# Run marks kept in one buffer over two graph convolutions, and four output slots in two later layers

## The chip, the cores and the metric

One core of one Trainium2 chip runs the whole program. The metric is device time in microseconds, from the first to the last instruction of the slowest (here the only) core. Five engines work side by side and meet at semaphores: PE (TensorE, matmuls), DVE (VectorE), ACT (ScalarE), POOL (GpSimd) and SP (SyncE, which here only issues DMAs and waits). Loads and stores of whole blocks are issued by SP, gathers and scatters of rows (indirect DMAs) by POOL. All of them run on the same 16 DMA engines.

## The reference

Four layers of a graph network over 50000 nodes of 128 features and 25000 edges sorted by destination. Each layer normalises its input, applies ReLU, calls one network and adds the result:

```python
edge_index = jnp.stack([src, dst])
h = jnp.maximum(_layernorm(x, axis=-1), 0.0)
x = x + _L0_gnn_ref(h, edge_index, ...)   # two convolutions, relu between them
h = jnp.maximum(_layernorm(x, axis=-1), 0.0)
x = x + _L1_gnn_ref(h, edge_index, edge_attr_50, ...)
h = jnp.maximum(_layernorm(x, axis=-1), 0.0)
x = x + _L2_gnn_ref(h, edge_index, edge_attr_128, ...)
h = jnp.maximum(_layernorm(x, axis=-1), 0.0)
x = x + _L3_gnn_ref(h, edge_attr_128, edge_index, ...)

def _sage_conv(x, src, dst, Wl, Wr, b, n_nodes):
    msgs = x[src]
    agg = jax.ops.segment_sum(msgs, dst, num_segments=n_nodes)
    cnt = jax.ops.segment_sum(jnp.ones((src.shape[0],), x.dtype), dst, num_segments=n_nodes)
    agg = agg / jnp.maximum(cnt, 1.0)[:, None]
    return agg @ Wl + x @ Wr + b
```

The part that matters here is the sum over the edges of one destination. Edges are sorted, so the edges of one destination are a run, and a running sum that restarts where a run starts gives the sum at the run's last edge.

## The kernel before

**Tiling.** Edges are padded to 25088 and cut into 49 groups (`NG`) of 512 (`ROWS`, that is 128 partitions by `J` = 4); nodes are padded to 98 groups (`NB`). Each layer is a phase: one block in which all engines run their own program, with a barrier at the end. The phases, in order of time, are setup, counting, sorting, `first_convolution`, `second_convolution`, `first_layer`, `second_layer`, `scores`, `softmax_by_source` and `third_layer`.

**The order of the work.** Each engine's program in a phase is written by `ring_loop(eng, steps, slots, stages)`. Every stage is a pair (lag, function); in step u the function works on group u minus lag, and the stages run in the order in which the list has them. `slots` is how many buffers rotate, and also how many steps one turn of the hardware loop holds; `half` runs a stage written for two buffers in a ring of four. So the order within a step is written by hand, and an instruction that waits holds up all that stands behind it on its engine, on SP as well.

**Run marks.** `same_dst` in DRAM holds one bf16 mark per edge: 1 if it has the same destination as the edge before it. `mask_row(g)` reads the 512 marks of group g and spreads them to all 128 partitions. DVE's `scan` multiplies the running sum by the mark and adds the next message (`tensor_tensor_scan`, lines 925, 1202). Both convolutions hold the marks in a tile `c1_mask` or `c2_mask` of two slots, so SP loads them once in each phase (lines 850, 1132), and before each load it waits with `wait_on_sync(sp, scanned, g - 1)` until the scan two groups back has freed the slot. In the second convolution this wait stands first in `load`, ahead of the loads of `yo` (own rows), `yn` (node rows), `xo` and `xn`, and of the six stores of `store`. POOL's `add_bias` (lines 1181, 1186) adds a bias to `xo` and `xn` as soon as they have landed, DVE adds them to the products (1210, 1217), and `node_sum` (1251) adds two SBUF tiles `hn` and `x1n`.

**Second layer.** SP's step is `load`, `load_x`, `store_attr`, `store`, `store_turned` (line 1855). `load` waits in its third place for the scan of this very step, so `store`, which sends the result rows `x3` (1839), comes after it. DVE's `add` (1916) may overwrite `x3` only when its store two groups back has landed. DVE's `factors` writes `ot`, the output rows (1935), two slots; it waits until POOL's scatter of two groups back (`written`, line 1876) has landed. POOL does four gathers (236) and four scatters (1876) per group. ACT writes both index tiles (1959, 1965). PE's step is `multiply` (2055, 2056), `pre` (2044 to 2046), `turn` (228) and two more.

**Third layer.** DVE's step is `finish`, `message`, `scan`. `finish` adds a bias to `vx` (2615) and writes the output rows `o` (2621, two slots), for which it waits on the scatter of two groups back; `message` (2592) multiplies two SBUF tiles. POOL does four scatters (2578) per group and nothing else.

Of the kernel before, what the change touches and what calls it, by code (L numbers as in the profile page):

```python
# [13 lines left out]
P = 128  # L14
D = 128
J = 4
# [58 lines left out]
def gnn_kernel(nc, ins, out, n_nodes, n_edges):  # L75
# [11 lines left out]
    with ExitStack() as ctx:  # L87
# [703 lines left out]
        def first_convolution():  # L791
# [5 lines left out]
            mask_landed = sem2("c1_mask_landed")  # L797
# [24 lines left out]
            with ExitStack() as phase:  # L822
# [6 lines left out]
                mask = tile("mask", [P, 2, ROWS], BF16)  # L829
# [14 lines left out]
                with nc.Block() as block:  # L844
                    @block.sync
                    def _(sp):
                        def load_mask(g, k, s, first):
                            if not first:
                                wait_on_sync(sp, scanned, g - 1)
                            sp.dma_start(mask[:, s, :], mask_row(g)).then_inc(mask_landed[s], 16)  # L850
# [20 lines left out]
                        ring_loop(sp, NG, 4, [(1, load_x), (3, half(load_mask)), (6, half(store_y)), (2, store_x)])  # L871
# [18 lines left out]
                    def _(dve):  # L890
# [24 lines left out]
                        def scan(g, k, s, first):  # L915
                            dve.wait_ge(src_turned, g + 1)
                            dve.wait_ge(mask_landed[s], 16 * (k + 1))
                            if not first:
                                dve.wait_ge(y_mm, g - 1)
                            if first and g == 0:  # L920
                                start = 0.0
                            else:
                                dve.wait_ge(scanned, g)
                                start = sums[:, 1 - s, ROWS - 1:ROWS]
                            dve.tensor_tensor_scan(sums[:, s, :], mask[:, s, :], psum[s][:, :], start, ALU.mult,
# [25 lines left out]
                        ring_loop(dve, NG, 4, [(3, factors), (3, normalise), (4, half(scan)), (2, measure), (5, half(evict))])  # L951
# [110 lines left out]
        def second_convolution():  # L1062
# [4 lines left out]
            mask_landed = sem2("c2_mask_landed")  # L1067
# [30 lines left out]
            with ExitStack() as phase:  # L1098
# [5 lines left out]
                mask = tile("mask", [P, 2, ROWS], BF16)  # L1104
# [21 lines left out]
                with nc.Block() as block:  # L1126
                    @block.sync
                    def _(sp):
                        def load(g, k, s, first):
                            if not first:  # L1130
                                wait_on_sync(sp, scanned, g - 1)
                            sp.dma_start(mask[:, s, :], mask_row(g)).then_inc(mask_landed[s], 16)
# [58 lines left out]
                    def _(dve):  # L1191
                        def scan(g, k, s, first):
                            dve.wait_ge(src_turned, g + 1)
                            dve.wait_ge(mask_landed[s], 16 * (k + 1))
# [7 lines left out]
                            dve.tensor_tensor_scan(sums[:, s, :], mask[:, s, :], psum[s][:, :], start, ALU.mult,  # L1202
# [531 lines left out]
        def second_layer():  # L1734
# [36 lines left out]
            written = sem2("l2_written")  # L1771
# [5 lines left out]
            with ExitStack() as phase:  # L1777
# [8 lines left out]
                out_idx = tile("out_idx", [P, 2, J], U32)  # L1786
# [15 lines left out]
                ot = tile("ot", [P, 2, J, D])  # L1802
# [8 lines left out]
                with nc.Block() as block:  # L1811
                    @block.sync
                    def _(sp):
# [41 lines left out]
                        ring_loop(sp, NG, 2, [(1, load), (3, load_x), (3, store_attr), (5, store), (7, store_turned)])  # L1855
# [7 lines left out]
                    def _(pool):  # L1863
# [14 lines left out]
                        ring_loop(pool, NG, 2, [(1, fetch), (6, write)])  # L1878
                        for n, sm in enumerate(written):
                            pool.wait_ge(sm, 16 * J * uses(NG, 2, n))  # L1880

                    @block.vector
                    def _(dve):
# [37 lines left out]
                        def factors(g, k, s, first):  # L1921
                            dve.wait_ge(std_ready, g + 1)
                            if not first:
                                dve.wait_ge(h_done, g - 1)
                            dve.reciprocal(scale[:, s, :], std[:, s, :]).then_inc(scale_done, 1)
                            dve.wait_ge(scale_done, 2 * g + 1)
                            dve.tensor_tensor(scale[:, s, :], scale[:, s, :],
# [3 lines left out]
                            dve.scalar_tensor_tensor(shift[:, s, :], means(stats[:, s]), -1.0, scale[:, s, :], ALU.mult,  # L1931
# [3 lines left out]
                            dve.tensor_tensor(ot[:, s], x3[:, s], across(rows["L3_gnn_bout"][:, :]), ALU.add  # L1935
# [757 lines left out]
```

## Time and profile before

| | us |
|---|---|
| median of 3 runs | 3819.0 (3807.01 to 3821.93) |
| the profiled execution | 3813.46 |
| its span, first to last instruction | 3811.7 |
| first convolution, 535 to 1042 | 507 |
| second convolution, 1042 to 1570 | 528 |
| first layer, 1575 to 2260 | 685 |
| second layer, 2260 to 2865 | 605 |
| third layer, 3505 to 3811 | 306 |

The phases follow one another with a barrier between, so what one of them gains or loses goes straight into the span. Within a phase the busy shares of the engines, what each waits for, and the distance from one group to the next say what binds it. The rows come below, in numbered groups.

### The profile page before, as it was taken

How to read it: one execution, taken by the hardware profiler on the slowest of the kernel's cores; microseconds unless marked ns; L12 is line 12 of the kernel's file. 1: busy time of each engine (PE TensorE's matmuls, PEld its weight loads, DVE VectorE, ACT ScalarE, POOL GpSimd, SP SyncE). 2: the span in 40 equal slices, each digit the busy share in tenths (PEclk: the TensorE clock that was granted, in tenths of full speed). 3: DMA queues.
4: the chain of work that ended last, by engine and by line, in shares of the span. 5: the costliest groups of instructions: out<-in, count | busy, mean ns of one | idle time of the engine just before them, and what ended most of it. 6: DMA issues, size and time to landing. Idle time of an engine off the chain costs nothing. (4 is left out here: it accounts for less than half of the span.)

```text
span 3811.7 us, 61986 instructions
## 1 busy us (share of the span) xinstructions
PE 2654.5 (70%) x13260; PEld 2010.5 (53%) x13260; DVE 2894.5 (76%) x6864; ACT 1839.1 (48%) x4372; POOL 2567.7 (67%) x2374
## 2 busy tenths in 40 slices
PE   4666317767667777677888858888877888861554
PEld 1333116666667776555555536666654555540443
DVE  8888327777689999699999968888866667746554
ACT  0555226766555666467676744444444555540000
POOL 0466337777588888587888846777766777750777
PEclk9889659999978888787777779889888999985555
DMA  8666997777689999777777766777774555542554
GB/s 151 173 203 197 111 71 227 221 228 221 196 284 341 344 340 347 237 234 249 248 248 248 253 219 228 259 267 264 260 242 130 164 163 162 162 124 46 166 160 128
DMA packets 719687, 811.84 MB, mean 213 GB/s; under 512 B 239080, under 2 KB 434078, under 8 KB 719596
## 3 DMA queue, kind: packets, MB, share of 16 engines
q1 hardware_dynamic: 625292, 660.32, 58.0%
q0 software_dynamic: 69056, 150.30, 12.8%
q10 hardware_dynamic: 25248, 0.20, 0.7%
q8 instruction: 33, 0.54, 0.1%
q14 instruction: 58, 0.48, 0.0%
HBM read 440.93 MB, written 395.29 MB: 219 GB/s over the span
## 5 line engine op out<-in xcount | busy, mean ns | idle before, releaser
L236 POOL DMA_INDIRECT l_hs<-h_table,l_idx x392 | 403.2, 1029 | 167.8 <-issue 113.4
L2578 POOL DMA_INDIRECT out<-l_o,l_row x196 | 217.9, 1112 | 163.3 <-DVE l_o L2621 105.8
L236 POOL DMA_INDIRECT c_xs<-x_table,c_idx_a x196 | 184.9, 943 | 155.7 <-ACT c_idx_b L972 96.2
L598 POOL DMA_INDIRECT sorted_edges<-sort_edge_in,sort_place_u x196 | 199.0, 1015 | 134.8 <-DMA sort_edge_in<-edge_rows 60.6
L1876 POOL DMA_INDIRECT out<-l_ot,l_out_idx x196 | 218.6, 1115 | 68.5 <-issue 57.0
L2178 POOL DMA_INDIRECT by_source<-sc_line,sc_place_u x196 | 212.9, 1086 | 69.9 <-issue 67.5
L236 POOL DMA_INDIRECT c_ys<-y_table,c_idx x196 | 203.2, 1037 | 82.8 <-issue 47.7
L236 POOL DMA_INDIRECT sc_xs<-x_table,sc_idx x196 | 188.0, 959 | 76.7 <-issue 58.4
L236 POOL DMA_INDIRECT c_xd<-x_table,c_idx_b x196 | 185.8, 948 | 59.8 <-issue 59.1
L1325 PE MATMUL bank<-w_L_gnn_W2l,c_sums 128*128 128x128 f32 x392 | 134.0, 437 | 130.2 <-DVE c_sums L1202 130.2
L461 DVE CUSTOM_DVE_ANT_0 sc_picked<-bank,sc_onehot_lo 128x392 f32<-128x392 f32 x196 | 109.5, 566 | 136.0 <-PE bank L489 131.0
L2055 PE MATMUL bank<-w,l_hd_t 128*128 128x128 f32 x392 | 133.4, 431 | 91.7 <-DVE l_sums L1902 91.7
L1325 PEld LDWEIGHTS bank<-w_L_gnn_W2l,c_sums 128*128 128x128 f32 x392 | 108.6, 325 | 141.4 <-DVE c_sums L1202 79.6
L1042 PE MATMUL bank<-w_L_gnn_W1l,c_sums 128*128 128x128 f32 x392 | 128.4, 413 | 68.5 <-DVE c_y L906 68.5
L1058 PEld LDWEIGHTS bank<-w,l_hn_t 128*128 128x128 f32 x784 | 128.1, 248 | 86.1 <-issue 86.0
L1972 ACT ACTIVATE l_hs_t<-bank 128x512 f32<-128x512 f32 x49 | 29.3, 598 | 294.8 <-PE bank L228 289.4
L1058 PE MATMUL bank<-w,l_hn_t 128*128 128x128 f32 x784 | 144.9, 344 | 34.5 <-DVE l_x L1557 34.4
L489 PE MATMUL bank<-sort_table,sort_hi_turned 128*128 128x392 f32 x392 | 162.5, 564 | 3.8
L2055 PEld LDWEIGHTS bank<-w,l_hd_t 128*128 128x128 f32 x392 | 109.3, 327 | 103.7 <-DVE l_sums L1902 61.3
L780 ACT ACTIVATE c_hn<-c_x1n,c_shift,c_scale 128x128 f32<-128x128 f32 x392 | 155.9, 480 | 13.7 <-DVE c_shift L1233 13.5
L1485 POOL TENSOR_TENSOR l_xn<-l_xn,k 128x512 f32<-128x512 f32 x98 | 128.9, 1336 | 49.7 <-DMA l_xn<-x_bare 49.7
L489 PE MATMUL bank<-sc_table,sc_hi_turned 128*128 128x392 f32 x392 | 151.8, 510 | 11.1 <-DVE sc_picked_cols L461 4.2
(346 smaller groups left out, 9395.0 us busy)
## 6 DMA issues: line engine op xcount, KB each, us to landing
c_xn<-x SPq DMA_DIRECT2D x196, 256.0 KB, 6.1
x_table<-l_x SPq DMA_DIRECT2D x147, 256.0 KB, 3.4
x_table<-x SPq DMA_DIRECT2D x49, 512.0 KB
y_table<-c_yn SPq DMA_DIRECT2D x98, 256.0 KB, 4.7
c_yn<-y_table SPq DMA_DIRECT2D x98, 256.0 KB
h_table<-c_hn SPq DMA_DIRECT2D x98, 256.0 KB, 6.9
x_bare<-c_xhn SPq DMA_DIRECT2D x98, 256.0 KB, 6.8
l_xn<-x_bare SPq DMA_DIRECT2D x98, 256.0 KB, 4.2
```

The source lines that it names most:

```text
L236: pool.indirect_dma_start(into[:, s, j, :], None, table_ap, bass.IndirectOffsetOnAxis(ap=idx[:, s, j:j + 1], axis=0)).then_inc(done, 16)
L489: pe.matmul(row_banks[a % n][:, 0:LO], t["hi_turned"][:, s, a * P:(a + 1) * P], t["table"][:, s, :], start=True, stop=True).then_inc(q["ro ...
L598: pool.indirect_dma_start(sorted_edges, bass.IndirectOffsetOnAxis(ap=place_u[:, s, a:a + 1], axis=0), edge_in[:, s, a, :], None).then_inc( ...
L780: last = act.activation(into[:, j, :], x[:, j, 0:D], ACT.Relu, bias=shift[:, j:j + 1], scale=scale[:, j:j + 1])
L1042: pe.matmul(o, in_order(sums[:, s, :], j), weights["L0_gnn_W1l"][:, :], start=True, stop=False)
L1058: last = pe.matmul(bank[:, j * D:(j + 1) * D], left[:, j * P:(j + 1) * P], right, start=True, stop=True)
L1325: pe.matmul(o, in_order(sums[:, s, :], j), weights["L0_gnn_W2l"][:, :], start=True, stop=False)
L1485: last = pool.tensor_tensor(xn[:, 2 * s + n], xn[:, 2 * s + n], across(k1[:, :]), ALU.add)
L1876: pool.indirect_dma_start(out, bass.IndirectOffsetOnAxis(ap=out_idx[:, s, j:j + 1], axis=0), ot[:, s, j, :], None).then_inc(written[s], 16)
L2055: pe.matmul(o, in_order(hd_t[:, s, :], j), w_2[:, 0, :], start=True, stop=False)
L2178: pool.indirect_dma_start(by_source, bass.IndirectOffsetOnAxis(ap=place_u[:, s, j:j + 1], axis=0), line[:, s, j, :], None).then_inc(placed ...
L2578: pool.indirect_dma_start(out, bass.IndirectOffsetOnAxis(ap=row[:, s, j:j + 1], axis=0), o[:, s % 2, j, :], None).then_inc(written[s % 2], 16)
```

## The change

The marks of all 49 groups get one buffer, `masks`, 25088 bf16 wide (50176 bytes per partition), that lives through both convolutions. The first loads each group's marks into their own columns, with no wait, in a ring of four semaphores. The second loads no marks. Both scans read `masks[:, bass.ds(g * ROWS, ROWS)]`, an address that depends on the loop's register. In the second and the third layer the output rows (`ot` with `out_idx`, and `o`) get four slots and four semaphores. In the second layer SP's order is turned round, with `store` cut in two.

```diff
-                            if not first:
-                                wait_on_sync(sp, scanned, g - 1)
-                            sp.dma_start(mask[:, s, :], mask_row(g)).then_inc(mask_landed[s], 16)
+                            sp.dma_start(masks[:, bass.ds(g * ROWS, ROWS)], mask_row(g)).then_inc(mask_landed[s], 16)
...
-                        ring_loop(sp, NG, 4, [(1, load_x), (3, half(load_mask)), (6, half(store_y)), (2, store_x)])
+                        ring_loop(sp, NG, 4, [(1, load_x), (3, load_mask), (6, half(store_y)), (2, store_x)])
...
-                            dve.tensor_tensor_scan(sums[:, s, :], mask[:, s, :], psum[s][:, :], start, ALU.mult,
+                            dve.tensor_tensor_scan(sums[:, c, :], masks[:, bass.ds(g * ROWS, ROWS)], psum[c][:, :], start, ALU.mult,
...
                             if not first:
-                                wait_on_sync(sp, scanned, g - 1)
-                            sp.dma_start(mask[:, s, :], mask_row(g)).then_inc(mask_landed[s], 16)
-                            if not first:
                                 sp.wait_ge(own_turned, g - 1)
...
-                            dve.wait_ge(mask_landed[s], 16 * (k + 1))
...
-                ot = tile("ot", [P, 2, J, D])
+                ot = tile("ot", [P, 4, J, D])
...
-                        def store(g, k, s, first):
+                        def store_x(g, k, s, first):
                             sp.wait_ge(x_done, g + 1)
                             sp.dma_start(block_rows(x3_table, g), flat(x3[:, s])).then_inc(x_stored[s], 16)
+
+                        def store_h(g, k, s, first):
...
-                        ring_loop(sp, NG, 2, [(1, load), (3, load_x), (3, store_attr), (5, store), (7, store_turned)])
+                        ring_loop(sp, NG, 2, [(5, store_x), (6, store_h), (7, store_turned), (4, store_attr), (1, load), (3, load_x)])
...
-                        ring_loop(pool, NG, 2, [(1, fetch), (6, write)])
+                        ring_loop(pool, NG, 4, [(1, half(fetch)), (6, write)])
...
-                o = tile("o", [P, 2, J, D])
+                o = tile("o", [P, 4, J, D])
...
-                                                        o[:, s % 2, j, :], None).then_inc(written[s % 2], 16)
+                                                        o[:, s, j, :], None).then_inc(written[s], 16)
```

**SP in the second convolution**, from the last store of one step to the loads of the next, in the hardware loop. Before:

```order
L1163 DMA x_bare<-c_xhn 128x512
L1132 ISA
L1132 DMA c_mask<-same_dst 128x512
L1135 ISA
L1135 DMA c_yo<-y_table 128x512
L1139 ISA
L1139 DMA c_yn<-y_table 128x512
```

and now:

```order
L1156 DMA x_bare<-c_xhn 128x512
L1128 ISA
L1128 DMA c_yo<-y_table 128x512
L1132 ISA
L1132 DMA c_yn<-y_table 128x512
L1132 ISA
L1132 DMA c_yn<-y_table 128x512
```

The load of the marks and the wait ahead of it are gone, so the load of `yo` is the first thing behind the stores.

**DVE in the second convolution**, from the measuring of the rows (`BN_STATS`) over the scan to `node_sum`, at the loop's end. Before:

```order
L771 BN_STATS c_stats<-c_x1n 128x6 x4
L1193 REGISTER_ALU
L1194 REGISTER_ALU
L1202 SCALAR_TENSOR_TENSOR c_sums<-c_mask,c_sums,bank 128x512
L1251 TENSOR_TENSOR c_xhn<-c_hn,c_x1n 128x512 x2
```

and now:

```order
L771 BN_STATS c_stats<-c_x1n 128x6 x4
L1186 REGISTER_ALU
L1194 ISA
L1194 SCALAR_TENSOR_TENSOR c_sums<-masks,c_sums,bank 128x512
L1243 TENSOR_TENSOR c_xhn<-c_hn,c_x1n 128x512 x2
```

The register instruction of the wait for the marks is gone, and one that makes the scan's address stands right ahead of the scan.

**SP in the second layer**, one whole step of the loop. Before:

```order
L1819 DMA l_ho<-h_table 128x512
L1822 ISA
L1822 DMA l_attr<-sorted_edges 128x4x128
L1826 REGISTER_ALU
L1826 DMA l_mask<-same_dst 128x514
...
L1835 DMA l_x<-x_own 128x512
...
L1848 DMA attr_tiled_rows<-l_attr_by_tile 128x512
L1839 ISA
L1839 DMA x_table<-l_x 128x512
L1841 DMA h_own<-l_h 128x512
```

and now:

```order
L1831 DMA x_table<-l_x 128x512
L1835 DMA h_own<-l_h 128x512
...
L1842 DMA attr_tiled_rows<-l_attr_by_tile 128x512
L1811 ISA
L1811 DMA l_ho<-h_table 128x512
L1814 ISA
L1814 DMA l_attr<-sorted_edges 128x4x128
L1818 REGISTER_ALU
L1818 DMA l_mask<-same_dst 128x514
...
L1827 DMA l_x<-x_own 128x512
```

The store of `x3` (`x_table<-l_x`), which stood behind the mark load and its wait for the scan, is now first in the step.

## Rows read from the trace of the kernel before

**Rows 1.** Windows of steady stretches: us, busy PE, PEld, DVE, ACT, POOL, clock, DMA, GB/s.

```profile
1200.00:1500.00 300.00, 225.78 (x1399) 219.00 (x1398) 292.89 (x554) 185.56 (x498) 243.25 (x204) 0.83 0.98 343
2320.00:2812.00 492.00, 407.09 (x1793) 311.11 (x1792) 404.91 (x1075) 222.93 (x515) 373.47 (x343) 0.89 0.78 261
3545.00:3790.00 245.00, 142.89 (x512) 113.56 (x512) 130.57 (x171) 0.00 (x0) 190.89 (x171) 0.50 0.57 159
```

**Rows 2.** Line 236 in 535 to 1045: duration ns min/median/max, first and last start; idle.

```profile
L236 POOL DMA_INDIRECT c_xd<-x_table,c_idx_b x196: 940/944/1025, 534.1 to 1018.1; - x196
...
  issue: 117.7, 386
```

**Rows 3.** Tile c_sums, second convolution: duration ns min/median/max, first and last start.

```profile
L1202 DVE TENSOR_TENSOR_SCAN c_sums<-c_mask,c_sums,bank x48: 1251/1262/1271, 1070.0 to 1555.5; 128x512 f32<-128x512 bf16 x48
```

**Rows 4.** Lines 1251 and 1243 in the second convolution: duration ns min/median/max.

```profile
L1251 DVE TENSOR_TENSOR c_xhn<-c_hn,c_x1n x96: 660/1594/2728, 1082.7 to 1565.9; 128x512 f32<-128x512 f32 x96
L1243 DVE SCALAR_TENSOR_TENSOR c_xh<-c_ho,c_x x49: 691/692/734, 1077.2 to 1568.1; 128x512 f32<-128x512 f32 x49
```

**Rows 5.** Timeline of the second convolution round one scan: start, us, what [idle before].

```profile
1306.81 1.04 PE L228 MATMUL bank<-ident,c_yn 128*128 128x128 f32 x8
...
1308.85 1.26 DVE L1202 TENSOR_TENSOR_SCAN c_sums<-c_mask,c_sums,bank 128x512 f32<-128x512 bf16 x1
1308.90 1.26 POOL L1181 TENSOR_TENSOR c_xo<-c_xo,b_L_gnn_b 128x512 f32<-128x512 f32 x1 [1.42 <-DMA c_xo<-x_dst]
...
1310.03 2.36 DVE L1251 TENSOR_TENSOR c_xhn<-c_hn,c_x1n 128x512 f32<-128x512 f32 x2
1310.12 3.40 POOL L1186 TENSOR_TENSOR c_xn<-c_xn,b_L_gnn_b 128x512 f32<-128x512 f32 x2
...
1310.36 0.35 SPq L1132 DMA_DIRECT2D c_mask<-same_dst  x1
```

**Rows 6.** Waits in 1090 to 1550, of POOL on a DMA: us in total, times, longest.

```profile
POOL c_xo L1181 <- DMA c_xo<-x_dst: 42.4, 41, 5.6
```

**Rows 7.** Lines of the second layer: count | busy us, mean ns | idle us before them, releasers.

```profile
L1876 POOL DMA_INDIRECT out<-l_ot,l_out_idx x196 | 218.6, 1115 | 68.5 <-issue 57.0 <-ACT l_out_idx L1965 9.7 <-ACT l_idx L1959 1.5
L236 POOL DMA_INDIRECT l_hs<-h_table,l_idx x196 | 205.7, 1049 | 93.1 <-issue 63.5 <-ACT l_idx L1959 29.6
L1927 DVE TENSOR_TENSOR l_scale<-l_scale,is_end 128x4 f32<-128x4 f32 x49 | 8.0, 164 | 6.1
```

**Rows 8.** Waits of DVE in 2320 to 2812; then the scans' durations, first and last start.

```profile
DVE l_x L1916 <- DMA x_table<-l_x: 33.0, 30, 1.7
DVE l_ot L1935 <- DMA out<-l_ot,l_out_idx: 27.3, 17, 2.8
...
L1902 DVE TENSOR_TENSOR_SCAN l_sums<-l_mask,l_sums,l_msg_t x48: 1262/1269/1285, 2300.3 to 2837.3; 128x512 f32<-128x512 bf16 x48
```

**Rows 9.** Timeline of the second layer: a late scan, and the next, on time.

```profile
2504.62 0.68 ACT L1996 ACTIVATE l_msg_t<-bank,c 128x512 f32<-128x512 f32 x1
...
2506.52 1.27 DVE L1902 TENSOR_TENSOR_SCAN l_sums<-l_mask,l_sums,l_msg_t 128x512 f32<-128x512 bf16 x1
...
2517.96 1.28 DVE L1902 TENSOR_TENSOR_SCAN l_sums<-l_mask,l_sums,l_msg_t 128x512 f32<-128x512 bf16 x1 [0.60 <-ACT l_msg_t L1996]
```

**Rows 10.** Third layer, tile l_o: duration ns min/median/max, first and last start.

```profile
L2578 POOL DMA_INDIRECT out<-l_o,l_row x196: 954/958/1475, 3522.9 to 3801.7; - x196
```

**Rows 11.** Timeline of the third layer, DVE and POOL, part of one group.

```profile
3593.54 0.69 DVE L2621 TENSOR_TENSOR l_o<-bank,l_vx 128x512 f32<-128x512 f32 x1 [2.91 <-DMA out<-l_o,l_row]
3594.15 0.68 DVE L2592 TENSOR_TENSOR l_msg<-l_vx,l_f 128x512 f32<-128x512 f32 x1
...
3595.94 0.67 DVE L2615 TENSOR_TENSOR l_vx<-l_vx,b_L_gnn_bout 128x512 f32<-128x512 f32 x1
...
3594.29 1.37 POOL L2578 DMA_INDIRECT out<-l_o,l_row  x1 [0.30 <-DVE l_o L2621]
3595.97 1.47 POOL L2578 DMA_INDIRECT out<-l_o,l_row  x1 [0.30 <-issue]
```

More of the change, by code:

```diff
@@ L915, in scan @@
                         def scan(g, k, s, first):
+                            c = s % 2
                             dve.wait_ge(src_turned, g + 1)
                             dve.wait_ge(mask_landed[s], 16 * (k + 1))
-                            if not first:
+                            if not (first and s < 2):
                                 dve.wait_ge(y_mm, g - 1)
@@ L950, in normalise @@
                                            ).then_inc(dst_normed, 1)
-                        ring_loop(dve, NG, 4, [(3, factors), (3, normalise), (4, half(scan)), (2, measure), (5, half(evict))])
+                        ring_loop(dve, NG, 4, [(3, factors), (3, normalise), (4, scan), (2, measure), (5, half(evict))])
                         dve.wait_ge(saved, NG)
@@ L1934, in factors @@
                                 dve.wait_ge(written[s], 16 * J * k)
-                            dve.tensor_tensor(ot[:, s], x3[:, s], across(rows["L3_gnn_bout"][:, :]), ALU.add
+                            dve.tensor_tensor(ot[:, s], x3[:, c], across(rows["L3_gnn_bout"][:, :]), ALU.add
                                               ).then_inc(o_done, 1)
@@ L1948, in repeats @@
                             dve.tensor_copy(dup[:, bass.ds(g * J, J)], r["dup_cols"][:, :]).then_inc(r_q["dup_taken"], 1)
-                        ring_loop(dve, NG, 2, [(5, factors), (2, encode), (4, add), (3, scan), (2, repeats),
-                                               (2, spread_own)])
+                        ring_loop(dve, NG, 4, [(5, factors), (2, half(encode)), (4, half(add)), (3, half(scan)),
+                                               (2, half(repeats)), (2, half(spread_own))])
                     @block.scalar
@@ L2007, in normalise @@
                             norm_apply(act, h5[:, s], x3[:, s], scale[:, s, :], shift[:, s, :]).then_inc(h_done, 1)
-                        ring_loop(act, NG, 2, [(2, copy_turned), (3, message), (5, out_index), (5, normalise), (4, root),
-                                               (0, index), (6, copy_own), (2, tile_attr)])
+                        ring_loop(act, NG, 4, [(2, half(copy_turned)), (3, half(message)), (5, out_index),
+                                               (5, half(normalise)), (4, half(root)), (0, half(index)),
+                                               (6, half(copy_own)), (2, half(tile_attr))])
                         act.wait_ge(counted, NG)
@@ L2617, in finish @@
                             dve.wait_ge(o_mm, g + 1)
-                            if not (first and s < 2):
-                                dve.wait_ge(written[c], 16 * J * (2 * k + s // 2))
+                            if not first:
+                                dve.wait_ge(written[s], 16 * J * k)
                             dve.wait_ge(x_biased, g + 1)
-                            dve.tensor_tensor(o[:, c, :, :], jd(psum[2 + c][:, :]), vx[:, s, :, D:2 * D], ALU.add
+                            dve.tensor_tensor(o[:, s, :, :], jd(psum[2 + c][:, :]), vx[:, s, :, D:2 * D], ALU.add
                                               ).then_inc(o_done, 1)
@@ L2647, in gnn_kernel @@
         sorted_columns()
-        first_convolution()
-        second_convolution()
+        with ExitStack() as both:
+            masks = both.enter_context(nc.sbuf_tensor("masks", [P, EDGES], BF16))
+            first_convolution(masks)
+            second_convolution(masks)
         first_layer()
```

35 lines of the change are left out of this document (16 added, 19 removed).

## The prediction

> **What bounds the kernel now.** The phases follow one another behind barriers, so I read the windows of steady stretches first [rows 1] and ask in each touched phase which engine leaves no room. Then I take the distance from one group to the next, from the first and last start of one line, and last the waits, to see who is held up by what the change removes.
>
> First convolution: POOL gathers without a break. A gather takes 0.944 us and the idle time after it is 117.7 / 386 = 0.305 us, nearly all of it plain issue [rows 2]. Eight per group make 8 x 1.25 = 10.0 us, and that is the phase's pace.
>
> Second convolution: the scans are (1555.5 - 1070.0) / 47 = 10.33 us apart [rows 3]. DVE is busy 292.9 of 300 us (98%), and the DMA engines 98% too, at 343 GB/s [rows 1]. Both look full. But DVE's 98% is not all work: line 1251, which adds two SBUF tiles, takes 0.66 us at best and 1.59 in the median, while line 1243, of the same size and also with two SBUF inputs, takes 0.69 each time [rows 4]. The timeline shows what differs: 1251 runs while POOL adds its biases (1181, 1186), and each draws the other out, two of them 2.36 and 3.40 us [rows 5]. A typical pair loses 2 x (1.59 - 0.66) = 1.9 us of DVE. So DVE's share depends on when POOL adds, POOL adds when `xo` has landed (it waits 42.4 us in 41 groups for that [rows 6]), and `xo` is loaded when SP gets past the wait for the scan. There the marks are issued at 1310.36, right behind the scan that began at 1308.85 [rows 5].
>
> Second layer: scans (2837.3 - 2300.3) / 47 = 11.43 us apart [rows 8]. POOL does four gathers of 1.049, four scatters of 1.115 and eight issue gaps of 0.30 [rows 7]: 11.06 us. A second ring is as long: a scan lets PE multiply, PE's products and transposes let ACT write the message, the message lets DVE scan. In the timeline one message ends at 2505.30 but the scan starts only at 2506.52, because DVE is late; the next scan starts 11.44 us on, 0.60 of it spent waiting for its message [rows 9]. DVE is late for two reasons in the waits: the store of `x3` (33.0 us, 30 times) and the scatter of `ot` (27.3 us, 17 times) [rows 8].
>
> Third layer: POOL scatters from 3522.9 to 3802.7 without a hole, (3801.7 + 0.96 - 3522.9) / 49 = 5.71 us per group [rows 10]. Four bare scatters are 4 x (0.958 + 0.30) = 5.03 us. The rest is collision again: scatters that meet DVE's `message` (2592) or bias add (2615) take 1.37 and 1.47 us [rows 11]. DVE is idle 2.91 us before 2621, for its slot; that holds up nothing, for POOL is the one that never stops.
>
> **First convolution: 0.** 49 mark loads stay; the wait for the scan ahead of each goes. SP no longer stands there ahead of `load_x` and the stores, but POOL, which sets the pace, waits for neither. The scan's address now costs DVE a register instruction. Its nearest row is 1927, also addressed by a register, with 6.1 / 49 = 0.12 us of idle time before it [rows 7]; DVE has over a quarter of its time free beside POOL's 10.0 us, which hides it. Without that cover it would be 6 us.
>
> **Second convolution: -20 us.** Per group 13 transfers of 256 KB stay (`yo`, two `yn`, `xo`, two `xn`, the gather, `ho`, `xh`, two `hn`, two `xhn`), 3.41 MB, and one of 0.13 MB goes. At 343 GB/s the old sum takes 10.3 us, which is the pace. The new one takes 3.41 / 0.343 = 9.94 us, and 9.74 if the last 2% of the DMA share fill up. Behind the removed wait on SP stand all the other DMAs of a step. Their own waits are older: the own and node rows' transposes, the last of which ends at 1307.85 [rows 5], 2.3 us before the scan's end at 1310.11. So loads go out up to 2.3 us earlier against the scan, and POOL's three adds, 4.7 us from 1308.90 on, would move ahead of 1251. That frees some of the 1.9 us, so DVE, at 10.33 - 1.9 = 8.4 us plus 0.12 for the address, is then not the bound. The pace is the DMA's, 9.74 to 9.94. I take 9.90: (10.33 - 9.90) x 47 = 20 us. Bounds: at best 0.59 x 47 = 28 us; at worst DVE keeps its collisions and pays 0.12 x 49 = 6 us on top.
>
> The DMA engines move 343 GB/s here [rows 1]. The Trainium skill ("DMA: Bandwidth & Descriptors", section Specifications) puts the limit of HBM at about 358 GB/s per core; the trace's steady stretch stays 4% under it. By that figure a group would take 3.41 / 0.358 = 9.5 us and the term would be 38 us.
>
> **Second layer: -12 us.** The store of `x3` moves to the front of SP's step. It was issued behind `load`, whose third wait is for the scan, at about a step's length after `x3` was ready; now it goes out as soon as SP has finished the step before. 33.0 us of waiting go. With four slots for `ot` the 27.3 us go as well, and the scatters' hold on ACT's `out_index`, behind which `index` is queued. What stands later in SP's step, the loads, keeps its place against the scan: they wait for this step's transposes and scan anyway, and the five stores ahead have their data by then. What is late next? POOL at 11.06 us and the ring over PE. So at most (11.43 - 11.06) x 47 = 17 us, not 60. Two bounds of equal length that jitter against each other do not both run full, so I take 12. From below: 0, if POOL is the only bound and only trades idle gaps.
>
> **Third layer: -8 us.** Two more slots let DVE run ahead until `vx` arrives, which SP loads behind `load_row`, four groups of scatters behind. The scatters don't start earlier, but DVE's two SBUF adds per group move to another place between them. A scatter is held up when an add of 0.68 us began just before it: with a scatter every 1.26 us and no fixed phase that is a chance of 0.68 / 1.26 = 0.54 and a mean of 0.34 us, 0.18 us per add, 0.37 per group. So 5.03 + 0.37 = 5.40 instead of 5.71, 14 us. That the new phase locks as well is as likely, so I take 8. Ends: no collision, 0.68 x 47 = 32 us gained; both each time, as in the group shown (0.96 + 0.96 + 1.37 + 1.47 + 1.20 = 5.96 us), 12 us lost.
>
> The rows show a scatter of 1.47 us beside an add and 0.96 alone [rows 11]. The Trainium skill ("SBUF — State Buffer", section SBUF: two separate sides) has the reason: DVE with two SBUF inputs and a GpSimd operation that reads SBUF exclude each other for a whole instruction. The trace agrees.
>
> Counting, sorting, first layer, scores and softmax are untouched: 0.
>
> **Sum.** 0 - 20 - 12 - 8 = -40 us. The profiled execution took 3813.5 us, the median is 3819.0; from 3816, between them, that gives **3776 us**.
>
> **The rivals.** *DVE stays the bound in the second convolution.* For it: DVE is busy 98% and waits for nothing. Against it: a fifth of that is collision, whose place hangs on the loads. It would give +6 - 12 - 8 = -14, 3802 us. *Only the second convolution gains*, since POOL's scatters and gathers run on as they are in the other two: -20, 3796 us. For it: POOL stands still in neither. Against it: 0.37 us a group above its own sum in the second layer. *The memory goes to its limit once SP feeds it without a pause*: 9.5 us a group, -38 - 12 - 8 = -58, 3758 us. What speaks against it: the share is at 98% already, so the engines and not the feeding seem full; it is the memory limit of the page cited above. *Slower, by collisions in the second convolution.* Loads come sooner by some amount; if POOL's adds then begin just before DVE's pair rather than well ahead, each of the pair waits out a whole add of 1.26 us. The pair now costs on average about 1.4 us above its least, and at its worst 2 x 1.26 = 2.5, as the maximum of 2.73 us for one shows [rows 4]. With half of that difference in every group, 0.55 + 0.12 = 0.67 us, 31 us are lost, and with nothing gained elsewhere that is 3847 us. It decides if the adds start within 1.2 us before the scan's end.
>
> **How the numbers follow.** The forecast has 0.52, with its own range 3760 to 3795. DVE stays the bound 0.14, only the second convolution 0.12, memory limit 0.13, slower 0.07; 0.02 are left. The range of 8 in 10 takes the page's case and DVE's in, and half of the third layer's ends: **3748 to 3812 us**. A measurement of this kernel can tell about 0.5%, 19 us, from no change, so the line is at 3800. Faster: 0.50 of the forecast, the memory case, most of the second rival and a little of the first, together 0.74. Within 0.5%: 0.20. Slower: 0.06.
>
> **What would show it.** In the second convolution scans 9.8 to 10.0 us apart, DVE below 97% with line 1251's median well under 1.59 us, and POOL's adds ahead of the scan's end; if scans stay at 10.3 and DVE at 98%, the first rival holds. In the first convolution gathers 10.0 us apart as before. In the second layer no wait of 1916 on the store and of 1935 on the scatter, the message as what DVE's scan waits for, scans about 11.1 us apart. In the third layer the wait for the scatter is still there or moved to `vx`, the scatters still without a hole, and their mean duration tells the rest: below 1.11 us a gain, above it a loss. Wrong altogether: a TensorE clock that falls further in the second layer, where it stands at 0.89 [rows 1], since its products lie on the ring.

## The result, and the profile after

The changed kernel takes 3794.6 us in the median of 14 runs (3779.8 to 3802.3), the kernel before 3810.0 (3798.7 to 3822.8) beside it; the ratio is 0.9954 with an interval of [0.9939, 0.9969]. That is a gain of 15 to 18 us, where 40 were forecast. The profiled execution has a span of 3799.7 us, the one of before 3811.7. Phases that the change doesn't touch differ between profiles by about as much: sorting took 393 us in the profile of before, 397 in that of after, and 405 to 417 in those of the experiments below. So profiles are compared phase by phase here, and total times only as ratios.

The same windows as in [rows 1], of the changed kernel: length, busy PE, PEld, DVE, ACT, POOL, then granted clock, DMA share and GB/s.

```profile
1200.00:1500.00 300.00, 234.56 (x1408) 227.76 (x1408) 249.18 (x556) 189.36 (x500) 247.04 (x206) 0.83 0.96 333
2320.00:2812.00 492.00, 409.86 (x1809) 313.98 (x1808) 406.15 (x1077) 223.62 (x516) 379.64 (x344) 0.89 0.78 263
3545.00:3790.00 245.00, 144.61 (x520) 115.01 (x519) 134.77 (x173) 0.00 (x0) 189.46 (x183) 0.50 0.55 162
```

DVE has room in the second convolution now, 83% instead of 98%, and the DMA engines a little, 0.96 instead of 0.98. Yet the pace has hardly moved. The scan's line and the line that collided before (1251, now 1243), with duration ns min/median/max, first and last start:

```profile
L1194 DVE TENSOR_TENSOR_SCAN c_sums<-masks,c_sums,bank x48: 1254/1266/1289, 1073.7 to 1553.3; 128x512 f32<-128x512 f32 x40, 128x512 f32<-128x512 bf16 x8
L1194 DVEq FUSED_REGOPS  x40: 64/64/64, 1113.4 to 1512.0; - x40
L1243 DVE TENSOR_TENSOR c_xhn<-c_hn,c_x1n x98: 657/680/2755, 1086.0 to 1568.3; 128x512 f32<-128x512 f32 x98
```

Scans are (1553.3 - 1073.7) / 47 = 10.20 us apart, before 10.33 [rows 3]: 6 us, not 20. Profiles of one and the same second convolution differ too: the three that have it as before show 10.33, 10.42 and 10.41, the six that have it as changed 10.20 to 10.26. By their means the phase gained (10.39 - 10.23) x 47 = 7.5 us. The collisions are gone, the median is 0.680 us where it was 1.594 [rows 4], and the scan's address costs 0.064 us. What PE and DVE wait for now is in the waits of 1090 to 1550 (us in total, times, longest):

```profile
PE bank L1317 <- DVE c_sums L1194: 102.0, 45, 2.9
...
DVE c_x1n L1209 <- PE bank L1056: 58.8, 85, 1.0
...
POOL c_xo L1174 <- DMA c_xo<-x_dst: 5.9, 2, 3.1
```

and in the timeline of one group, DVE, PE and POOL in turn (start, us, what):

```profile
1308.85 1.25 DVE L1194 TENSOR_TENSOR_SCAN c_sums<-masks,c_sums,bank 128x512 f32<-128x512 f32 x1
...
1315.31 0.69 DVE L1209 TENSOR_TENSOR c_x1n<-bank,c_xn 128x512 f32<-128x512 f32 x1 [0.93 <-PE bank L1056]
1316.50 0.69 DVE L1209 TENSOR_TENSOR c_x1n<-bank,c_xn 128x512 f32<-128x512 f32 x1 [0.51 <-PE bank L1056]
...
1317.79 1.40 DVE L771 BATCH_NORM_STATS2 c_stats<-c_x1n 128x6 f32<-128x256 f32 x4
1319.11 1.26 DVE L1194 TENSOR_TENSOR_SCAN c_sums<-masks,c_sums,bank 128x512 f32<-128x512 f32 x1
...
1310.24 0.73 PE L1317 MATMUL bank<-w_L_gnn_W2l,c_sums 128*128 128x128 f32 x2 [2.29 <-DVE c_sums L1194]
...
1313.35 3.11 PE L1056 MATMUL bank<-w_L_gnn_W2r,c_yn_t 128*128 128x128 f32 x16
...
1310.33 1.79 POOL L236 DMA_INDIRECT c_ys<-y_table,c_idx  x1 [0.83 <-issue]
...
1315.97 1.28 POOL L1174 TENSOR_TENSOR c_xo<-c_xo,b_L_gnn_b 128x512 f32<-128x512 f32 x1
```

POOL's adds now run before the scan, as forecast. What is left is a ring over two engines: scan (1308.85 to 1310.10), PE's products with the sums (to 1313.35), PE's 16 node products (to 1316.5), DVE's second node add, the statistics, scan again at 1319.11, 10.26 us on. PE stands idle for 2.29 us of it, waiting for the scan, while the node products, which don't need the scan, are queued behind those that do.

Second layer: the scans' row, two waits of 2320 to 2812, and the timeline round one message on ACT, DVE and SP.

```profile
L1896 DVE TENSOR_TENSOR_SCAN l_sums<-l_mask,l_sums,l_msg_t x48: 1282/1283/1286, 2303.7 to 2840.5; 128x512 f32<-128x512 bf16 x48
```

```profile
DVE l_sums L1896 <- ACT l_msg_t L1991: 65.4, 43, 2.5
...
ACT l_attr_t L1971 <- DMA attr_turned_rows<-l_attr_t: 23.3, 28, 1.8
```

```profile
2516.77 0.60 ACT L1967 ACTIVATE l_hs_t<-bank 128x512 f32<-128x512 f32 x1 [5.50 <-PE bank L228]
2517.93 0.60 ACT L1971 ACTIVATE l_attr_t<-bank 128x512 f32<-128x512 f32 x1 [0.56 <-DMA attr_turned_rows<-l_attr_t]
2518.43 0.68 ACT L1991 ACTIVATE l_msg_t<-bank,c 128x512 f32<-128x512 f32 x1
...
2519.14 1.28 DVE L1896 TENSOR_TENSOR_SCAN l_sums<-l_mask,l_sums,l_msg_t 128x512 f32<-128x512 bf16 x1 [1.36 <-ACT l_msg_t L1991]
...
2512.61 1.04 SPq L1839 DMA_DIRECT2D attr_turned_rows<-l_attr_t  x1
```

Scans are (2840.5 - 2303.7) / 47 = 11.42 us apart, before 11.43 [rows 8]. DVE's two old waits are gone; it waits for the message in every group, 43 times in the window. The message is later: averaged over groups 6 to 46 it starts 9.49 us after the scan's end, before 9.05, and the copy of `attr_t` ahead of it on ACT at 8.99, before 8.56. That copy has a wait that wasn't there: for the store of `attr_t` two groups back. POOL, meanwhile, is as good as full. Its lines in 2320 to 2812 (count | busy us, mean ns | idle us before them, releasers):

```profile
L1870 POOL DMA_INDIRECT out<-l_ot,l_out_idx x172 | 198.4, 1154 | 52.4 <-issue 52.4
L236 POOL DMA_INDIRECT l_hs<-h_table,l_idx x172 | 181.2, 1054 | 60.0 <-issue 60.0
```

It waits for nothing but issue. Four scatters, four gathers and eight gaps of 0.305 make 11.27 us, 0.15 under the pace, where the forecast had 11.06.

Third layer: the scatters' row, and DVE's wait in 3540 to 3780.

```profile
L2574 POOL DMA_INDIRECT out<-l_o,l_row x196: 955/962/1473, 3524.3 to 3788.9; - x196
```

```profile
DVE l_o L2617 <- PE bank L2634: 83.2, 45, 2.0
```

(3788.9 + 0.96 - 3524.3) / 49 = 5.42 us a group against 5.71 [rows 10]: 14 us in this pair of profiles. DVE waits for PE, no longer for the scatters of its slot. Of the 170 recorded scatters of 3545 to 3790, 59 took 1.2 us or more before; now it is 27 of 182. The other three profiles with two slots have 46 to 49 of 173 or 174, so this pair shows the difference large.

### The profile page after: what moved, and what is told of

It is laid out like the page before. It is cut to its first block and busy times, and to the rows that moved or that the text cites. A ratio compares the mean times of both kernels' runs of the same rounds, so it can differ in the third digit from the quotient of the medians.

```text
span 3799.7 us, 61520 instructions
## 1 busy us (share of the span) xinstructions
PE 2662.0 (70%) x13260; PEld 2023.1 (53%) x13260; DVE 2835.4 (75%) x6864; ACT 1844.7 (49%) x4372; POOL 2563.1 (67%) x2374
## 5 line engine op out<-in xcount | busy, mean ns | idle before, releaser
L236 POOL DMA_INDIRECT l_hs<-h_table,l_idx x392 | 409.5, 1045 | 168.8 <-issue 114.3
L2574 POOL DMA_INDIRECT out<-l_o,l_row x196 | 206.2, 1052 | 161.0 <-DVE l_o L2617 101.9
L236 POOL DMA_INDIRECT c_ys<-y_table,c_idx x196 | 225.3, 1150 | 109.6 <-issue 68.8
L236 POOL DMA_INDIRECT sc_xs<-x_table,sc_idx x196 | 203.3, 1037 | 76.0 <-issue 56.1
L2174 POOL DMA_INDIRECT by_source<-sc_line,sc_place_u x196 | 201.2, 1026 | 68.5 <-issue 66.1
```

Source lines behind the costliest of these rows:

```text
L236: pool.indirect_dma_start(into[:, s, j, :], None, table_ap, bass.IndirectOffsetOnAxis(ap=idx[:, s, j:j + 1], axis=0)).then_inc(done, 16)
L2174: pool.indirect_dma_start(by_source, bass.IndirectOffsetOnAxis(ap=place_u[:, s, j:j + 1], axis=0), line[:, s, j, :], None).then_inc(placed ...
L2574: pool.indirect_dma_start(out, bass.IndirectOffsetOnAxis(ap=row[:, s, j:j + 1], axis=0), o[:, s, j, :], None).then_inc(written[s], 16)
```

## The experiments

Distances between scans are the last start less the second, over 47 groups; the third layer's are worked out as above.

**Each part alone.** The convolutions' part on the kernel before:

> The kernel before with the convolutions' part alone (one marks buffer, no mark loads and no wait for the scan in the second convolution); second and third layer as before. Theory A, the parts act only in their own phase: the second convolution's scans go from 10.33 to 10.20 us apart, -6 us, so 3804 us beside a kernel before of 3810; collisions of line 1251 are gone (median 0.68 us). Theory B, the phases influence each other (start state, queues): the gain differs from -6 by over 4 us, or the scans' distance isn't 10.20.

Measured: ratio 0.9986 [0.9974, 0.9999], -5 us; scans 10.22 us apart, node sums 0.678 us in the median. As theory A said.

The second layer's part alone:

> The kernel before with the second layer's part alone (four slots for ot and out_idx, the stores of x3 and h first in SP's step). Theory A: 0 us, scans 11.42 apart, since the waits on the x3 store and the ot scatter give way to ACT's wait for the store of attr_t (about 0.4 us a group). Theory B, the part was worth its forecast and something else took it in the full change: -12 us.

Measured: scans 11.42 apart, ACT waits 23.9 us for the store of `attr_t` in 28 groups. The ratio is 0.9979 [0.9964, 0.9994], -8 us, of which the layer's own length explains 1 to 3 us; its third layer, left as it was, happened to take 5.59 us a group rather than 5.71. The steady pace gained nothing, and where the rest of the 8 us came from is not shown.

The third layer's part alone:

> The kernel before with the third layer's part alone (four slots for o). Theory A, the scatters meet DVE's two adds of two SBUF inputs at another place: groups 5.40 to 5.45 us apart instead of 5.71, -13 to -15 us. Theory B, the whole gain of the change comes from elsewhere: 0.

Measured: 5.42 us a group, as theory A said, but the ratio is 0.9995 [0.9979, 1.0011], which holds at most 8 us of gain. The profiles of the four kernels with two slots show 5.71, 5.64, 5.59 and 5.60, those of the eight with four slots and DVE's bias add 5.37 to 5.49, mean 5.43: (5.635 - 5.43) x 49 = 10 us. The 14 us came from a profile of before at the slow end of its own spread. The three parts alone add up to -5, -8 and -2 us, near the 15 to 18 of the whole.

**The second convolution: ring or bytes.** On the changed kernel:

```diff
 def multiply(g, k, s, first):                # PE
+    for n in range(2):
+        pe.wait_ge(node_copied[n], g + 1)
+        ...
+        products(pe, psum[6 + n], ...).then_inc(node_mm[n], 1)
     pe.wait_ge(scanned, g + 1)
     ...
-    for n in range(2):
-        ...
 def add(g, k, s, first):                     # DVE
-    (x1 add)
     for n in range(2):
         (x1n add)
+    (x1 add)
```

> The changed kernel, with PE's node products (16 matmuls, 3.1 us) put ahead of the wait for the scan in the second convolution, and DVE's node adds ahead of its x add. Nothing is left out. Theory A, the second convolution is bound by the ring scan, PE's sum products, PE's node products, DVE's node adds, statistics, scan: the node products move into PE's idle 2.3 us, the period falls from 10.20 to 9.3 us by DVE's own chain, or to about 9.8 if the DMA engines fill up first, so -19 to -40 us beside the changed kernel (3755 to 3776). Theory B, the bytes bound it: 3.41 MB at the 333 GB/s seen are 10.24 us, so the period stays at 10.2 and the time at 3795, DMA share 0.96 or more.

Measured: ratio 0.9847 [0.9832, 0.9863], 0.0107 or 41 us better than the changed kernel. Its window, scans and node sums:

```profile
1200.00:1500.00 300.00, 228.80 (x1560) 217.40 (x1560) 292.55 (x614) 201.89 (x551) 263.52 (x226) 0.95 1.03 367
```

```profile
L1194 DVE TENSOR_TENSOR_SCAN c_sums<-masks,c_sums,bank x48: 1261/1268/1282, 1081.8 to 1525.9; 128x512 f32<-128x512 f32 x40, 128x512 f32<-128x512 bf16 x8
L1243 DVE TENSOR_TENSOR c_xhn<-c_hn,c_x1n x98: 666/684/2607, 1093.9 to 1539.9; 128x512 f32<-128x512 f32 x98
```

```profile
1306.19 2.05 PE L1056 MATMUL bank<-w_L_gnn_W2r,c_yn_t 128*128 128x128 f32 x16 [0.68 <-ACT c_yn_t L1274]
1308.66 0.73 PE L1323 MATMUL bank<-w_L_gnn_W2l,c_sums 128*128 128x128 f32 x2 [0.41 <-DVE c_sums L1194]
```

(1525.9 - 1081.8) / 47 = 9.45 us, with the same bytes: 367 GB/s, where 333 flowed before this edit and 343 in [rows 1]. So neither number was a limit of the memory; the ring was the bound. Now DVE is busy 97.5%, with a part of the collisions back: the pair takes 1.02 us on average, where the changed kernel has 0.70. The DMA engines' share is 1.03 as well, and no run separates the two as the next bound. The granted clock went from 0.83 to 0.95 in this stretch, and the 16 node products take 2.05 us instead of 3.11. It did not follow a shorter idle time: PE is busy 228.8 of 300 us here and 234.6 in the changed kernel, and it now waits about as long in total, ahead of the node products, for ACT's copies. In 1090 to 1520:

```profile
PE bank L1056 <- ACT c_yn_t L1274: 87.5, 45, 3.7
...
PE bank L1323 <- DVE c_sums L1194: 11.6, 22, 1.0
```

What raised the clock is not shown, nor how much of the 41 us it gave.

Next, the two things that the change took out, each put back into the changed kernel: the wait without the load (`wait_on_sync(sp, scanned, g - 1)` ahead of `load`), and the load, into a buffer that nobody reads, without the wait.

> The changed kernel with SP's wait for the scan of the group before put back in the second convolution, without the mark load. Theory A, the wait made the old pace (loads late, POOL's adds beside DVE's line 1243/1251 pair): scans 10.33 to 10.43 us apart again, the node sums' median over 1 us, +5 to +10 us beside the changed kernel. Theory B, the bytes made it: 10.20 stays.

> The changed kernel with the 0.13 MB of marks loaded again in each group of the second convolution, into a spare buffer that nobody reads, and without the wait for the scan. Theory A (the wait, not the bytes): 10.20 to 10.25 us apart, 0 us beside the changed kernel. Theory B (bytes): 10.33 or more, +6 us or more; by bytes alone 3.54 / 3.41 x 10.20 = 10.6 us, +19 us.

Measured: with the wait back 10.26 us apart, ratio 0.9949 [0.992, 0.9979]; with the bytes back 10.26 as well, at 345 GB/s, ratio 0.9973 [0.9961, 0.9985]. The six profiles without either show 10.20 to 10.26, so what either costs can't be told from nothing, and none alone gives the 10.33 to 10.42 of the profiles with both. For the wait theory A was wrong on the pace. It is the wait that brings the collisions back, though only in part: the pair takes 1.03 us on average, where the changed kernel has 0.70, the kernel before 1.45 and the run with the bytes alone 0.71. The window and the row with the wait back:

```profile
1200.00:1500.00 300.00, 234.59 (x1413) 227.79 (x1413) 268.93 (x556) 188.48 (x501) 242.25 (x206) 0.83 0.98 332
```

```profile
L1245 DVE TENSOR_TENSOR c_xhn<-c_hn,c_x1n x98: 660/688/2736, 1104.0 to 1589.9; 128x512 f32<-128x512 f32 x98
```

DVE is 90% busy there and still waits for PE. The ring is as long as in the changed kernel, so the collisions fill idle time.

The last one asks what marks and wait are worth once the ring is cut: the node products first, in the kernel before.

> The kernel before, mark loads and wait included, with the node products ahead of the scan's products in the second convolution (the same edit as in the run on the changed kernel, which gave 9.50 us per group). Theory A, the bytes and the wait bound once the ring is cut: (3.41 + 0.13) MB at the 367 GB/s seen there are 9.65 us, and the late loads keep POOL's adds beside DVE's pair, which costs a full DVE up to 1.4 us more: 9.7 to 10.3 us per group. Theory B, marks and wait are worth nothing at any pace: 9.50.

Measured: ratio 1.0001 [0.9974, 1.0028]: no gain at all from the edit that gave 41 us on the changed kernel, and a pace, 10.45 us, above what either theory had; A lies nearer.

```profile
1200.00:1500.00 300.00, 220.50 (x1372) 211.78 (x1373) 293.13 (x546) 177.46 (x484) 244.16 (x201) 0.86 0.99 340
```

```profile
L1251 DVE TENSOR_TENSOR c_xhn<-c_hn,c_x1n x98: 665/1461/2616, 1100.5 to 1593.6; 128x512 f32<-128x512 f32 x98
```

```profile
1308.29 3.17 DVE L1251 TENSOR_TENSOR c_xhn<-c_hn,c_x1n 128x512 f32<-128x512 f32 x2
...
1307.97 2.95 POOL L1186 TENSOR_TENSOR c_xn<-c_xn,b_L_gnn_b 128x512 f32<-128x512 f32 x2
```

DVE is full here, with collisions in it. Its own work accounts for the 1.0 us a group between this run and the one with the same edit on the changed kernel: busy 97.7% of 10.45 us against 97.5% of 9.45. Of that the pair has 2 x (1.40 - 1.02) = 0.76 us, and the small operation on `shift` ahead of it, drawn out from 0.17 to 0.44 us, another 0.27. The bytes are not the bound, for 3.54 MB at 367 GB/s would be 9.65 us. So the kernel before had two bounds almost on top of each other: DVE with its collisions, and the ring. The change removed the first alone, this edit the second alone, and each was worth next to nothing; both together give (10.33 - 9.45) x 47 = 41 us, and behind the cut ring the change is worth (10.45 - 9.45) x 47 = 47 us.

**The second layer: what took the place of the two waits.** First, four slots for `attr_t`, so that the copy doesn't wait; then, with two slots, only SP's order:

```diff
-ring_loop(sp, NG, 2, [(5, store_x), (6, store_h), (7, store_turned), (4, store_attr), (1, load), (3, load_x)])
+ring_loop(sp, NG, 2, [(3, store_attr), (5, store_x), (6, store_h), (7, store_turned), (1, load), (3, load_x)])
```

> The changed kernel with four slots for attr_t in the second layer, so that ACT's copy no longer waits for the store of two groups before. Nothing is left out. Theory A, that wait (23.3 us in 28 groups) took the place of the two that the change removed: the copy starts 8.56 us after a scan's end instead of 8.99, the scans are about 11.1 us apart instead of 11.41, POOL's sum of 8 x 0.30 + 4 x 1.045 + 4 x 1.137 = 11.13 being next: -10 to -14 us beside the changed kernel. Theory B, POOL's gathers and scatters bound the layer already, the wait is slack: 11.4 us stays, 0.

> The changed kernel with the stores of attr_t and attr_by_tile put back to lag 3 and to the front of SP's step in the second layer, two slots as before. Nothing is left out. Theory A, the change lost its gain by issuing this store a step later, behind three others: ACT's wait of 23.3 us goes and the scans are 10.9 us apart as with four slots, -25 us beside the changed kernel. Theory B, the four slots helped in another way (SP's order doesn't matter): 11.4 stays.

Measured: four slots give 10.88 us between scans and a ratio of 0.9878 [0.9858, 0.9898], 29 us better than the changed kernel; the order alone 10.87 and 0.9919 [0.9894, 0.9943], 13 us better. In the second the copy of `attr_t` no longer waits for the store, in 2320 to 2800:

```profile
DVE l_sums L1896 <- ACT l_msg_t L1991: 45.4, 44, 2.2
...
ACT l_attr_t L1971 <- PE bank L228: 12.8, 43, 0.4
```

The message starts 8.94 us after the scan's end instead of 9.49, and 0.55 us is just what a group became shorter. The layer's steady gain is (11.42 - 10.87) x 47 = 26 us, as theory A said for this run, but the time as a whole fell by only half of that, and the record doesn't show where the rest went. For the four slots theory A had said 10 to 14 us, too little, because POOL's operations shrank too. With the order alone, in 2320 to 2812:

```profile
L1870 POOL DMA_INDIRECT out<-l_ot,l_out_idx x179 | 192.0, 1073 | 54.6 <-issue 54.6
L236 POOL DMA_INDIRECT l_hs<-h_table,l_idx x176 | 181.7, 1033 | 64.7 <-issue 57.4 <-ACT l_idx L1954 7.2
```

POOL's sum is 4 x (1.073 + 1.033) + 8 x 0.305 = 10.86 us, which is the pace; it was 11.27 with the store late. So the order of the stores is shown to be the cause, but 0.41 of the 0.55 us can be read in POOL's operations as well as in the ring, and no run says which of the two led. Here too the clock rose, from 0.89 to 0.94.

Then the same ring at another place: ACT's message ahead of its copies.

```diff
-ring_loop(act, NG, 4, [(2, half(copy_turned)), (3, half(message)), (5, out_index),
+ring_loop(act, NG, 4, [(3, half(message)), (2, half(copy_turned)), (5, out_index),
```

> The changed kernel with ACT's message ahead of its copies of the transposed tiles in the second layer; the wait for the store of attr_t stays. Nothing is left out. Theory A, the ring scan, PE's products, message, scan sets the pace, and the message stands on ACT behind copies that it doesn't need: it starts 6.9 us after the scan's end instead of 9.5, DVE then scans when its own work is done, 11.13 us by POOL's sum: -13 us beside the changed kernel, and the wait for the attr_t store becomes harmless. Theory B, POOL bounds already: scans 11.4 us apart as before, 0.

Measured: ratio 0.9881 [0.9855, 0.9907], 28 us better than the changed kernel, scans 10.72 us apart. Timeline, and POOL's waits of 2320 to 2800:

```profile
2605.17 0.69 ACT L1991 ACTIVATE l_msg_t<-bank,c 128x512 f32<-128x512 f32 x1 [3.31 <-PE bank L2042]
...
2608.10 0.60 ACT L1967 ACTIVATE l_hs_t<-bank 128x512 f32<-128x512 f32 x1 [2.24 <-PE bank L228]
```

```profile
POOL l_hs L236 <- issue: 50.4, 165, 0.3
POOL out L1870 <- issue: 47.0, 154, 0.3
...
POOL l_hs L236 <- ACT l_idx L1954: 11.8, 11, 5.4
```

But for one gap of 5.4 us POOL runs at its own issue of 0.3 us, and the tiles that PE transposes now wait for the gather. This is POOL's bound: its operations make 4 x (1.088 + 1.040) + 8 x 0.305 = 10.95 us, and the last 35 groups are 10.93 us apart (the first scans ran ahead, 8.6 to 9.9 apart). The runs with the store early or with four slots have 10.89 there. The message does not move up to the 6.9 us of theory A but to 8.5, because PE and ACT now wait for POOL.

**The third layer: the bias on PE.** It takes away one of DVE's two operations on two SBUF tiles (names shortened):

```diff
 for j in range(J):
-    last = pe.matmul(bank_j, in_order(sums[:, s % 2, :], j), Wout, start=True, stop=True)
+    pe.matmul(bank_j, share[:, :], bias_rows, start=True, stop=False)
+    last = pe.matmul(bank_j, in_order(sums[:, s % 2, :], j), Wout, start=False, stop=True)
 ...
-dve.tensor_tensor(vx[:, s, :, D:2 * D], vx[:, s, :, D:2 * D], bias_rows, ALU.add)
```

> The changed kernel, in the third layer the bias added by PE (one product more per tile, a matrix of 1/128 with the 128 equal bias rows, into the same bank), so that DVE's add of two SBUF inputs goes and only the message is left as such. Nothing is left out. Theory A, a scatter is drawn out only when such an add of DVE begins just before it: groups 5.03 + 0.18 = 5.2 us apart instead of 5.4 to 5.5, -10 us beside the changed kernel. Theory B, the scatters' long ones come from something else (DMA traffic, the message alone): 5.4 stays, 0; with PE's four products more on the ring and nothing gained it could be some us slower.

Measured: ratio 1.0073 [1.0046, 1.01], 45 us slower than the changed kernel. Theory A missed, and theory B with its "some us" by far. The scatters are short, all but one, but they stop:

```profile
L2577 POOL DMA_INDIRECT out<-l_o,l_row x196: 952/958/1341, 3545.2 to 3852.8; - x196
```

```profile
3652.50 1.27 DVE L2608 TENSOR_TENSOR_SCAN l_sums<-l_mask,l_sums,bank 128x512 f32<-128x512 bf16 x1
3657.91 0.69 DVE L2616 TENSOR_TENSOR l_o<-bank,l_vx 128x512 f32<-128x512 f32 x1 [4.14 <-PE bank L2637]
3658.52 0.68 DVE L2591 TENSOR_TENSOR l_msg<-l_vx,l_f 128x512 f32<-128x512 f32 x1
3659.12 1.27 DVE L2608 TENSOR_TENSOR_SCAN l_sums<-l_mask,l_sums,bank 128x512 f32<-128x512 bf16 x1
...
3659.42 0.96 POOL L2577 DMA_INDIRECT out<-l_o,l_row  x1 [1.86 <-DVE l_o L2616]
```

A ring lay just below POOL's pace here as well: scan 1.27, PE's products 2.24, output add and message 0.6 each until the next begins, some 4.9 us with the gaps. The edit adds four products (eight more matrix instructions in the trace). From the scan's end to the output add it is 3.87 us on average in 3545 to 3790, in the changed kernel 2.44, and a group takes 6.30 us. This layer's granted clock did not fall meanwhile, it rose, from 0.50 (half speed, 1.2 GHz) to 0.66:

```profile
3545.00:3790.00 245.00, 175.94 (x776) 154.53 (x777) 95.39 (x115) 0.00 (x0) 148.75 (x155) 0.66 0.53 146
```

The message's multiplication is still there, but POOL stands still when it comes, and of 155 scatters one is long. That fits scatters which are long only beside such an operation of DVE; what taking away the bias add alone would gain is not shown.

**Together.** The node products first, the message first, the bias on PE, on the changed kernel. The forecast was written before the bias edit's price was known.

> The changed kernel with three edits that each left the computation whole: node products first in the second convolution, the message first on ACT in the second layer, the bias by PE in the third. Theory A, they act in separate phases and add up: -41, -28 and -10 us, so about 3716 us beside a kernel before of 3810 (ratio 0.975). Theory B, they share something (TensorE's clock, which rose in two of them): less than two thirds of the sum, above 3743 us.

Measured: ratio 0.9897 [0.9856, 0.9937], the sum missed because of the third edit: 6.31 us a group in the third layer against 5.43 are 43 us, or 0.011. In the other two phases the gains stand together: 9.46 and 10.78 us between scans, as in the single runs. Without the third edit that makes about 0.979; this version was not run. The best version that ran is the changed kernel with the node products first, ratio 0.9847.

## Why the prediction was right or wrong

The direction was right and the time lies in the range, between 3748 and 3812. The size was not: 15 to 18 us instead of 40. Part of the hit is luck: the sum started from 3816 us, and the kernel before ran at 3810; without these 6 us the time would lie outside the forecast's own 3760 to 3795.

- **First convolution, 0: right.** 9.90 us between scans before and 9.91 after, POOL's pace. The address by a register costs 0.064 us, hidden.
- **Second convolution, -20: what the change sets free was right, the next bound was wrong, and with it the size.** SP's loads go out earlier, POOL's adds move ahead of the scan, DVE falls to 83% and line 1251's collisions go, all as written. The step that failed is "The pace is the DMA's, 9.74 to 9.94". It took the bytes at 343 GB/s for the next bound and left out the ring over PE, which measures 10.20. A row that points to it stood in the trace of before, in 1090 to 1550: `PE bank L1325 <- DVE c_sums L1202: 120.6, 45, 3.7`, PE waiting for the scan in every group. With the ring cut, the same bytes run in 9.45 us at 367 GB/s, so the bandwidth of [rows 1] was the kernel's demand, not a limit. The Trainium skill ("DMA: Bandwidth & Descriptors", section Specifications) has about 358 GB/s for a core; the 367 of that stretch, by the profile's count, lie above it, so the measurement decides, and the rival that rested on it (9.5 us a group as soon as SP feeds without a pause) did not come, since feeding was not what held the pace.
- **Second layer, -12: wrong, 0 in the pace.** The two waits went as forecast. The failed step is "the five stores ahead have their data by then". They have, but that asks only whether SP waits. The store of `attr_t` went from lag 3 to lag 4 and behind three others, and its slot came free later than ACT wanted it: 23.3 us of waiting on ACT, ahead of the message. In groups 6 to 46 a ring of 11.0 us with DVE 0.5 late became a ring of 11.5 with nobody late. A second step failed beside it: POOL's 11.06 us was taken as fixed, and 17 us as the most that could be gained. It was 11.27 with the store late and 10.86 with the store early, and the remedy gave 26 us in the pace.
- **Third layer, -8: 14 in the pair of profiles, 10 over all of them.** The term was sized between the two; scatters meet adds less often (27 long ones of 182, before 59 of 170), and the random phase's 5.40 us lies close to the mean of 5.43. Whether the phase is random is not shown. The argument had one hole that cost nothing here: the ring over PE, 4.9 us, 0.5 below the pace.
- **The rivals.** "Only the second convolution gains" came nearest in time (3796 us) with the wrong phase in it: the third layer gained more. "DVE stays the bound" was wrong on DVE and right that the pace hardly moves. The chance of 0.74 was for faster by over 0.5%, with the line at 3800 us: the time lies below that line, but beside the kernel before the gain is 0.46%, just under what the line stood for.

## What to carry to other kernels

When a change frees the engine that is full, don't take the next engine by its busy share or by GB/s: walk the ring from one scan to the next over every engine in the timeline and add up its pieces, for it was close under the pace in all three touched phases: 10.2 of 10.3 us, 11.0 of 11.4, 4.9 of 5.4 to 5.7. In an in-order queue look for work that does not need what it is queued behind (node products behind the scan, a message behind copies); it was worth 41 and 28 us here, the 41 only after the other bound was gone. When stores are reordered, ask not only whether their data is ready but who waits for the slot that each one frees.

## What was not expected of the hardware

The granted clock moved with every ring that was touched: from 0.83 to 0.95 in the second convolution, from 0.89 to 0.94 and 0.95 in the second layer, from 0.50 to 0.66 in the third, and sixteen products took 2.05 us where they had taken 3.11. In the second and third layer PE had become busier (410 to 422 and 428 of 492 us, 145 to 176 of 245), in the second convolution it had not (235 to 229 of 300), so busy time alone does not explain it. The DMA engines showed 367 GB/s and a share of 1.03 in the fastest stretch. And the gathers pay when DVE doesn't: freed of POOL's adds, DVE's pair of SBUF adds fell on the first gather of a group (1.79 us in the group shown, where 0.94 is the least), and the mean gather of the second convolution rose from 1.04 to 1.17 us, which cost nothing, as POOL had room there.
